# A tile loop's hand-written order: three steps of VectorE and one each of ScalarE and GpSimd change places

## The chip, the cores and the metric
One core of one Trainium2 chip. The metric is the device time of one execution in microseconds (us), as the median of several. Engines are named as in the profile: PE is TensorE's matmul, PEld its weight load, DVE is VectorE, ACT is ScalarE, POOL is GpSimd, SP is SyncE, which only issues DMAs here.

## The reference, cut to what matters
The reference is a transformer block on x of 2 batches x 1024 tokens x 512 columns in float32. Its first half is linear attention, its second a mixture of experts with a shared network.

```
h = layernorm(x) * (1 + ca) + sa
q, k, v, g = h @ Wq.T + bq, h @ Wk.T + bk, h @ Wv.T + bv, sigmoid(h @ Wg.T + bg)
q, k = elu(rope(q)) + 1, elu(rope(k)) + 1          # 16 heads of 32, rope by sin/cos tables
per chunk of 64 tokens: S += k^T v; Z += sum k; out = g * (q S) / (q Z + 1e-6)
x = x + ga * (out @ Wo.T + bo)
h = layernorm(x) * (1 + cb) + sb                   # then router, experts, shared network
```

The change touches the first half alone.

## The kernel before, in words
The attention half works on 16 tiles of 128 tokens (8 in each batch, the batches taken in turn). It is a software pipeline: step n handles five tiles at once, each at another stage. A function that is called with (j, b) and a lag d works on tile n - d, where n = 2j + b. In step n:

- tile n+2: `mean1` (DVE: bn_stats at line 666, bn_aggr at 669), `root1` (POOL: 431, 433) and `norm1` (DVE: 681 and 686) make the first layernorm.
- tile n+1: `hT_turn` (PE, 809) transposes the normalized rows into PSUM bank 0, `hT_high` (ACT, 507) casts them to the high half and `hT_low` (DVE, 711) subtracts for the low half. Every product is made of three passes over such halves (line 99), so the k product of the next step needs `hT_low`.
- tile n: the k, v, q and g products on PE (12 matmuls of 128x512 each); `k_evict` (638), `q_evict` (674), `v_evict` (649) and `g_evict` (729) on DVE; rope as `cosine` on DVE (600), `sine` on POOL (416) and their sum `rotated` on DVE (610); `exponential` on ACT (481, 483); `features` on DVE (632).
- tile n-1: `chunk_states(half)` on PE (848), `running_state(half)` on DVE (621, two instructions), `block_diagonal` on POOL (408), `numerators` on PE (918) and `output` on DVE (736 to 749). `chunk_states(1)` writes the PSUM that `running_state(0)` of the same step reads, and waits for it.
- tile n-2: the o product on PE, `scaled_bias` (POOL, 424), `residual` (DVE: 693, 700, 702, 706), `root2` (POOL: 440, 442), `norm2` (DVE: 717, 724).
- tile n-3: `h2T_turn` (PE), `h2T_high` (ACT), `h2T_low` (DVE), router, stores.

Each engine runs its own instruction stream in the order in which its `step` function lists the calls; semaphores join the streams. No planner is there: the order is written by hand. PE's order in a step is k product, `chunk_states(0)`, `h2T_turn`, v product, `chunk_states(1)`, oT transpose, router, q product, qT transpose, o product, `hT_turn`, g product, `numerators`. Steps run from n = -2 to 18; those from 4 to 13 are a device loop of two steps a turn. DVE's preparation of modulation vectors and split weights stands ahead of step -2, between steps -1 and 0, and between steps 1 and 2. SP's order in a step is the load of x for tile n+2, the stores of x2 and h2, the load of x for the residual, the store of h2T.

Waits that matter here, all by semaphores: `hT_high` waits for `hT_turn`; `hT_turn` waits for `q_evict` and for `norm1` of the step before; `h2T_turn` of step n+1 waits for `norm2` of step n; the v product waits for `g_evict` of the step before; `norm1`'s second instruction waits for `root1`, `norm2`'s second for `root2`.

Of the kernel before, what the change touches and what calls it, by code (L numbers as in the profile page):

```python
# [40 lines left out]
def lag(j, b, d):  # L41

    return j + (b - d) // 2, (b - d) % 2


def real(j, b, d):

    return not isinstance(j, int) or 0 <= 2 * j + b - d < NT
# [124 lines left out]
def attention(nc, io, scr):  # L173

    with ExitStack() as ctx:
# [129 lines left out]
        with nc.Block() as block:  # L305
# [85 lines left out]
            @block.gpsimd  # L391
            def _(pool):
                pool.memset(ident[:], 0.0).then_inc(const_ready, 1)
                pool.memset(minus_half[:], -0.5).then_inc(const_ready, 1)
                for i in range(2):
                    pool.memset(v_buf[i][:, :, P:SW], 1.0).then_inc(const_ready, 1)
                    pool.memset(state[i][:, 1], 0.0).then_inc(const_ready, 1)
                pool.wait_ge(const_ready, 6)
                pool.affine_select(out=ident[:], in_=ident[:], compare_op=ALU.not_equal, fill=1.0, base=0,
                                   pattern=[[-1, P]], channel_multiplier=1).then_inc(const_ready, 1)  # L400

                def block_diagonal(j, b, half):

                    jl, bl = lag(j, b, 1)
                    groups = slice(2 * half, 2 * half + 2)
                    wait_tile(pool, state_done, j, b, 1, 4, 2 * half + 2)
                    wait_tile(pool, n_mm, j, b, 2)
                    pool.tensor_tensor(blocks[:, :, groups, :], state[bl][:, :, groups, :],  # L408
                                       group_mask[:].unsqueeze(1).unsqueeze(1).broadcast_to((P, 2, 2, SW)),
                                       ALU.mult).then_inc(blocks_done, 1)  # L410

                def sine(j, b, n):
                    wait_tile(pool, (q_out if n == "q" else k_out), j, b)
                    wait_tile(pool, rope_done[n], j, b, 1)
                    pool.sem_inc(waited_pool, 1)
                    pool.tensor_tensor(t2[:, qk[n]].rearrange("p (h e) -> p h e", e=DK),  # L416
                                       y[:, qk[n]].rearrange("p (h e) -> p h e", e=DK),
                                       sin_t[:, j, :].unsqueeze(1).broadcast_to((P, H, DK)),
                                       ALU.mult).then_inc(rope_sin[n], 1)

                def scaled_bias(j, b):
                    jl, bl = lag(j, b, 2)
                    pool.wait_ge(xres_in[bl], 16 * (jl + 1))
                    pool.tensor_tensor(xres[bl][:], xres[bl][:], mod["gabo"][:, bl, :], ALU.add)\
                        .then_inc(xg_done, 1)

                def root1(j, b):
                    jn, bn = lag(j, b, -2)
                    wait_tile(pool, mv1_done, j, b, -2)
                    pool.sem_inc(waited_pool, 1)  # L430
                    pool.tensor_scalar(rs1[bn][:, 0:1], mv1[bn][:, 1:2], LN_EPS, None, ALU.add).then_inc(rs1_a, 1)
                    wait_tile(pool, rs1_a, j, b, -2)
                    pool.tensor_tensor(rs1[bn][:, 1:2], rs1[bn][:, 0:1], minus_half[:], ALU.pow)\
                        .then_inc(rs1_done, 1)

                def root2(j, b):
                    jl, bl = lag(j, b, 2)
                    wait_tile(pool, mv2_done, j, b, 2)
                    pool.sem_inc(waited_pool, 1)
                    pool.tensor_scalar(rs2[bl][:, 0:1], mv2[bl][:, 1:2], LN_EPS, None, ALU.add).then_inc(rs2_a, 1)  # L440
                    wait_tile(pool, rs2_a, j, b, 2)
                    pool.tensor_tensor(rs2[bl][:, 1:2], rs2[bl][:, 0:1], minus_half[:], ALU.pow)\
                        .then_inc(rs2_done, 1)

                def step(j, b):
                    if real(j, b, 0):
                        sine(j, b, "k")
                    if real(j, b, 1):
                        block_diagonal(j, b, 0)
                    if real(j, b, 2):  # L450
                        scaled_bias(j, b)
                    if real(j, b, 1):
                        block_diagonal(j, b, 1)
                    if real(j, b, -2):
                        root1(j, b)
                    if real(j, b, 0):
                        sine(j, b, "q")
                    if real(j, b, 2):
                        root2(j, b)

                run_steps(pool, step)

            @block.scalar
            def _(act):
# [33 lines left out]
                def qT_copy(j, b):  # L498
                    wait_tile(act, qT_mm, j, b, 1)
                    wait_tile(act, n_mm, j, b, 2)  # L500
                    nc.scalar.copy(qT[:], bank[3][:].rearrange("p (g t) -> p g t", g=NG)).then_inc(qT_done, 1)

                def hT_high(j, b):
                    jn, bn = lag(j, b, -1)
                    wait_tile(act, hT_mm, j, b, -1)
                    wait_tile(act, g_mm, j, b, 1)
                    nc.scalar.copy(hT[bn][:, 0], bank[0][:].rearrange("p (c t) -> p c t", c=KC)).then_inc(hT_hi, 1)
# [5 lines left out]
                def step(j, b):  # L513
                    if real(j, b, 3):
                        h2T_high(j, b)
                    if real(j, b, 0):
                        exponential(j, b, "k")
                    if real(j, b, 2):
                        oT_high(j, b)
                    if real(j, b, 1):  # L520
                        qT_copy(j, b)
                    if real(j, b, 0):
                        exponential(j, b, "q")
                    if real(j, b, -1):
                        hT_high(j, b)
                    if real(j, b, 0):
                        tanh(j, b)

# [9 lines left out]
            def _(dve):  # L538
# [124 lines left out]
                def mean1(j, b):  # L663
                    jn, bn = lag(j, b, -2)
                    dve.wait_ge(x_in[bn], 16 * (jn + 1))
                    nc.vector.bn_stats(st1[:], xin[bn]).then_inc(st1_done, 1)
                    wait_tile(dve, st1_done, j, b, -2)
                    dve.sem_inc(waited_dve, 1)
                    nc.vector.bn_aggr(mv1[bn][:], st1[:]).then_inc(mv1_done, 1)
# [84 lines left out]
                def step(j, b):  # L754
                    if real(j, b, 0):
                        k_evict(j, b)
                        cosine(j, b, "k")
                    if real(j, b, 1):
                        running_state(j, b, 0)
                    if real(j, b, 3):  # L760
                        h2T_low(j, b)
                    if real(j, b, 0):
                        rotated(j, b, "k")
                        v_evict(j, b)
                    if real(j, b, 1):
                        running_state(j, b, 1)
                    if real(j, b, 0):
                        features(j, b, "k")
                    if real(j, b, 2):
                        oT_low(j, b)  # L770
                    if real(j, b, 3):
                        logits_copy(j, b)
                    if real(j, b, -2):
                        mean1(j, b)
                    if real(j, b, 0):
                        q_evict(j, b)
                        cosine(j, b, "q")
                    if real(j, b, -2):
                        norm1(j, b)
                    if real(j, b, 0):  # L780
                        rotated(j, b, "q")
                    if real(j, b, 2):
                        residual(j, b)
                    if real(j, b, 0):
                        features(j, b, "q")
                    if real(j, b, -1):
                        hT_low(j, b)
                    if real(j, b, 2):
                        norm2(j, b)
                    if real(j, b, 0):  # L790
                        g_evict(j, b)
                    if real(j, b, 1):
                        output(j, b)
# [972 lines left out]
```

## Time and profile before

| what | value |
|---|---|
| time of the kernel, median of 3 runs | 948.89 us (948.68 to 949.92) |
| the profiled execution's own time | 948.81 us |
| its span | 946.9 us |
| mean granted TensorE clock | 0.966 of full speed |
| PE busy | 876.4 us, 93% |
| DVE busy | 531.4 us, 56% |
| POOL busy | 238.7 us, 25% |
| ACT busy | 202.3 us, 21% |

The span is the time between the first and last instruction that the profile holds; the execution's own time is 1.9 us longer. The attention half takes about the first 423 us of the span, the experts the rest. The busy shares are means over both halves; in the attention half DVE is far busier than its 56%.

### The profile page before, as it was taken

How to read it: one execution, taken by the hardware profiler on the slowest of the kernel's cores; microseconds unless marked ns; L12 is line 12 of the kernel's file. 1: busy time of each engine (PE TensorE's matmuls, PEld its weight loads, DVE VectorE, ACT ScalarE, POOL GpSimd, SP SyncE). 2: the span in 40 equal slices, each digit the busy share in tenths (PEclk: the TensorE clock that was granted, in tenths of full speed). 3: DMA queues.
4: the chain of work that ended last, by engine and by line, in shares of the span. 5: the costliest groups of instructions: out<-in, count | busy, mean ns of one | idle time of the engine just before them, and what ended most of it. 6: DMA issues, size and time to landing. Idle time of an engine off the chain costs nothing.

```text
span 946.9 us, 12129 instructions
## 1 busy us (share of the span) xinstructions
PE 876.4 (93%) x4416; PEld 639.2 (68%) x4416; DVE 531.4 (56%) x893; ACT 202.3 (21%) x349; POOL 238.7 (25%) x221
## 2 busy tenths in 40 slices
PE   4579899999999999688999999999999999999996
PEld 1256677777777778566777576677577676666674
DVE  3867999899999987646652232222233222232357
ACT  2221222222222222124111221211222111121110
POOL 0112554444445544300001212222120231121100
PEclk9789999999999999877999999999999999999998
DMA  8800222122221211549237877887786894892574
GB/s 299 290 28 1 89 92 78 66 66 72 72 88 67 89 56 56 178 152 403 94 90 258 301 226 252 269 277 250 249 275 233 296 312 168 294 288 73 176 248 178
DMA packets 65131, 166.82 MB, mean 176 GB/s; under 512 B 12352, under 2 KB 12992, under 8 KB 64448
## 3 DMA queue, kind: packets, MB, share of 16 engines
q1 hardware_dynamic: 51328, 121.94, 36.6%
q10 hardware_dynamic: 8640, 31.46, 9.0%
q0 software_dynamic: 5120, 12.85, 5.7%
q8 instruction: 27, 0.44, 0.2%
q14 instruction: 16, 0.13, 0.0%
HBM read 140.25 MB, written 25.97 MB: 176 GB/s over the span
## 4 chain that ended last, share of the span: by engine, by line
PE 49%; DVE 4%; ACT 1%; issue 1%; DMA 1%; ACTq 0%; DVEq 0%
PE psum L99 34%; PE psum L1643 8%; PE psum L1663 5%; PE psum L1629 1%; DVE acc L1400 1%; DMA rows<-in_ws 1%; PE psum L1651 1%; DVE rows L1369 0%; ACT area L1275 0%; DVE area L1374 0%; DVE acc L1394 0%; DVE acc L1386 0%; DVE top_i L1439 0%; DVE wx_dn L1450 0%; DVE acc L1382 0%
## 5 line engine op out<-in xcount | busy, mean ns | idle before, releaser
L99 PE MATMUL psum<-area 128*128 128x512 f32 x1056 | 258.2, 400 | 8.7 <-DVE area L1374 6.8
L99 PEld LDWEIGHTS psum<-area 128*128 128x128 f32 x1056 | 198.7, 192 | 64.5 <-issue 23.8
L99 PE MATMUL psum<-area,hT 128*128 128x512 f32 x768 | 198.3, 407 | 11.6 <-DVE hT L711 10.7
L99 PEld LDWEIGHTS psum<-area,hT 128*128 128x128 f32 x768 | 142.3, 192 | 47.3 <-DVE hT L711 13.9
L99 PE MATMUL psum<-tokens,area 128*128 128x512 f32 x528 | 127.6, 395 | 0.4 <-DVE acc L1382 0.4
L1242 POOL DMA_INDIRECT x_scratch<-ye,row_of_slot x32 | 45.8, 1430 | 313.1 <-DVE ye L1416 220.6
L99 PEld LDWEIGHTS psum<-tokens,area 128*128 128x128 f32 x528 | 97.4, 188 | 25.1 <-issue 5.7
L1369 DVE TENSOR_TENSOR rows<-sil,psum 128x512 f32<-128x512 f32 x44 | 30.2, 687 | 132.5 <-PE psum L99 126.2
L416 POOL TENSOR_TENSOR scratch<-scratch,sin_t 128x512 f32<-128x512 f32 x32 | 53.1, 1660 | 112.4 <-DVE scratch L638 98.5
L1643 PE MATMUL psum<-wx_gu,xs 128*64 128x352 f32 x512 | 79.3, 462 | 0.0
L1386 DVE SCALAR_TENSOR_TENSOR acc<-psum,sig,acc 128x512 f32<-128x512 f32 x48 | 35.6, 749 | 48.2 <-PE psum L99 48.2
L1643 PEld LDWEIGHTS psum<-wx_gu,xs 128*64 128x64 f32 x512 | 35.3, 137 | 39.7 <-issue 39.7
L1268 ACT ACTIVATE sil<-psum 128x512 f32<-128x512 f32 x44 | 26.3, 598 | 137.2 <-PE psum L99 137.2
L1275 ACT CAST area<-rows 128x512 fp32r<-128x512 f32 x44 | 27.2, 619 | 124.6 <-DVE rows L1369 124.6
L408 POOL TENSOR_TENSOR blocks<-state,group_mask 128x528 f32<-128x528 f32 x32 | 48.7, 1521 | 10.9 <-DVE state L621 10.9
L822 PE MATMUL psum<-scratch,c_silu 128*128 128x512 f32 x48 | 27.0, 720 | 23.7 <-DMA scratch<-in_wmod 23.7
L481 ACT ACTIVATE scratch<-scratch 128x512 f32<-128x512 f32 x32 | 20.2, 632 | 129.6 <-DVE scratch L610 129.6
L1374 DVE TENSOR_TENSOR area<-rows,area 128x512 fp32r<-128x512 f32 x44 | 30.5, 692 | 30.2 <-ACT area L1275 30.2
L1408 DVE TENSOR_TENSOR xgu<-xg,psum 128x352 f32<-128x352 f32 x16 | 8.3, 521 | 69.5 <-ACT xg L1292 69.5
L99 PE MATMUL psum<-wo_hi,oT 128*128 128x512 f32 x128 | 46.9, 429 | 0.0
L1663 PE MATMUL psum<-wx_dn,xguT 128*64 128x512 f32 (+1 forms) x192 | 44.8, 601 | 0.0
L610 DVE TENSOR_TENSOR scratch<-scratch 128x512 f32<-128x512 f32 x32 | 36.6, 1145 | 5.1 <-POOL scratch L416 5.1
(147 smaller groups left out, 1010.8 us busy)
## 6 DMA issues: line engine op xcount, KB each, us to landing
wx_gu<-in_wg_x SPq DMA_DIRECT2D x32, 704.0 KB, 7.1
wx_gu<-in_wu_x SPq DMA_DIRECT2D x32, 704.0 KB, 9.2
wx_dn<-in_wd_x SPq DMA_DIRECT2D x32, 512.0 KB, 5.2
tokens<-h2T_scratch ACTq DMA_DIRECT2D x6, 2048.0 KB, 9.9
area<-h2T_scratch ACTq DMA_DIRECT2D x6, 2048.0 KB, 9.8
h2T_scratch<-h2T SPq DMA_DIRECT2D x16, 512.0 KB, 2.9
scratch<-in_wmod SPq DMA_DIRECT2D x6, 1024.0 KB, 6.1
wx_dn<-in_wd_x SPq DMA_DIRECT2D x32, 192.0 KB, 6.2
```

Source lines behind the costliest of these rows:

```text
L99: last = nc.tensor.matmul(out, l, r, start=start and n == 0, stop=stop and n == len(passes) - 1)
L408: pool.tensor_tensor(blocks[:, :, groups, :], state[bl][:, :, groups, :], group_mask[:].unsqueeze(1).unsqueeze(1).broadcast_to((P, 2, 2, SW)),
L416: pool.tensor_tensor(t2[:, qk[n]].rearrange("p (h e) -> p h e", e=DK), y[:, qk[n]].rearrange("p (h e) -> p h e", e=DK), sin_t[:, j, :].uns ...
L610: nc.vector.tensor_tensor(pairs(y), pairs(t1), pairs(t2)[:, :, ::-1], ALU.add)\
L822: last = nc.tensor.matmul(bank[2][:] if n == "gb" else mod_bank[m % 4], c_silu[:, c].rearrange("p b m -> p (b m)"), stage[slot[n]][:, c * ...
L1242: pool.indirect_dma_start(x2_rows, bass.IndirectOffsetOnAxis(row_of_slot[:, e:e + 1], 0), ye[h * CAP:(h + 1) * CAP, :], None, compute_op=A ...
L1275: nc.scalar.copy(guT[c][:, 0], gu).then_inc(gu_hi, 1)
L1369: v.tensor_tensor(gu, sil[:], pair[c][1][:], ALU.mult).then_inc(gu_done, 1)
L1374: v.tensor_tensor(guT[c][:, 1], gu, raw(guT[c][:, 0]), ALU.subtract).then_inc(gu_lo, 1)
L1386: v.scalar_tensor_tensor(acc[:, i], down_bank(u, r)[:], sig[:, i:i + 1], acc[:, i], ALU.mult, ALU.add)\
L1643: last = nc.tensor.matmul(ps[half, 0:F], xs[:, c, half], wx_gu[:, p % 2, h, n * XGU + c * F:n * XGU + (c + 1) * F], start=c == 0, stop=c = ...
L1663: last = nc.tensor.matmul(psY[half, :], xguT[0:k, c, half], wx_dn[0:k, h, c * D:(c + 1) * D], start=c == 0, stop=c == FX - 1)
```

## The change
Nothing is added or removed: the same instructions with the same operands and the same waits stand in another order on three engines.

- POOL: `sine` of q comes before `root1` instead of after it.
- ACT: `hT_high` comes before `exponential` of q instead of after it.
- DVE: `mean1` goes from ahead of `q_evict` to behind `cosine` of q; `norm1` from ahead of `rotated` of q to behind `hT_low`; `hT_low` from behind `features` of q to directly behind `rotated` of q, so ahead of `norm1`, `residual` and `features` of q.

```
@@ pool step @@
                         block_diagonal(j, b, 1)
+                    if real(j, b, 0):
+                        sine(j, b, "q")
                     if real(j, b, -2):
                         root1(j, b)
-                    if real(j, b, 0):
-                        sine(j, b, "q")
@@ scalar step @@
                         qT_copy(j, b)
+                    if real(j, b, -1):
+                        hT_high(j, b)
                     if real(j, b, 0):
                         exponential(j, b, "q")
-                    if real(j, b, -1):
-                        hT_high(j, b)
@@ vector step @@
                         logits_copy(j, b)
-                    if real(j, b, -2):
-                        mean1(j, b)
                     if real(j, b, 0):
                         q_evict(j, b)
                         cosine(j, b, "q")
                     if real(j, b, -2):
-                        norm1(j, b)
+                        mean1(j, b)
                     if real(j, b, 0):
                         rotated(j, b, "q")
+                    if real(j, b, -1):
+                        hT_low(j, b)
+                    if real(j, b, -2):
+                        norm1(j, b)
                     if real(j, b, 2):
                         residual(j, b)
                     if real(j, b, 0):
                         features(j, b, "q")
-                    if real(j, b, -1):
-                        hT_low(j, b)
                     if real(j, b, 2):
                         norm2(j, b)
```

## Rows read from the trace of the kernel before

**Rows 1.** Windows of 20 us: busy us by engine, PE clock, DMA share, GB/s.
```profile
220.00:240.00 20.00, 19.19 (x118) 15.50 (x115) 18.24 (x32) 4.91 (x9) 9.98 (x9) 1.00 0.18 64
```
**Rows 2.** Waits of PE, then DVE, 100 to 340 us: total, times, longest.
```profile
PE psum L99 <- DVE hT L711: 8.2, 11, 0.8
...
DVE scratch L674 <- PE psum L99: 10.6, 11, 1.0
```
**Rows 3.** Timeline, one step of the loop: start, us, engine, line [idle before <-releaser].
```profile
250.43 0.69 DVE L674 TENSOR_TENSOR scratch<-psum,bias_q 128x512 f32<-128x512 f32 x1 [1.02 <-PE psum L99]
...
251.33 1.66 POOL L416 TENSOR_TENSOR scratch<-scratch,sin_t 128x512 f32<-128x512 f32 x1 [0.85 <-DVE scratch L674]
...
251.76 1.78 DVE L681 SCALAR_TENSOR_TENSOR xhat<-rows,mv,mod_ca 128x512 f32<-128x512 f32 x1
...
253.46 0.63 PE L809 MATMUL psum<-ident,rows 128*128 128x128 f32 x4
...
254.85 0.68 DVE L693 TENSOR_TENSOR proj<-psum,mod_ga 128x512 f32<-128x512 f32 x1
...
257.31 0.69 DVE L632 SCALAR_TENSOR_TENSOR scratch<-scratch 128x512 f32<-128x512 f32 x1
257.92 0.68 DVE L711 TENSOR_TENSOR hT<-psum,hT 128x512 fp32r<-128x512 f32 x1
...
258.65 3.07 PE L99 MATMUL psum<-area,hT 128*128 128x512 f32 x12 [0.70 <-DVE hT L711]
...
259.29 0.75 DVE L724 SCALAR_TENSOR_TENSOR h_both<-proj,rs,mod_sb 128x512 f32<-128x512 f32 x1
...
263.70 0.89 DVE L621 TENSOR_TENSOR state<-psum,state 128x264 f32<-128x264 f32 x2
...
265.79 0.72 PE L848 MATMUL psum<-v,scratch 64*128 64x132 f32 x8
...
271.36 0.69 DVE L674 TENSOR_TENSOR scratch<-psum,bias_q 128x512 f32<-128x512 f32 x1 [0.91 <-PE psum L99]
```
**Rows 4.** Timeline of DVE: the q evictions of steps 2, 14 and 15.
```profile
103.62 0.69 DVE L674 TENSOR_TENSOR scratch<-psum,bias_q 128x512 f32<-128x512 f32 x1
...
355.34 0.69 DVE L674 TENSOR_TENSOR scratch<-psum,bias_q 128x512 f32<-128x512 f32 x1 [1.97 <-PE psum L99]
...
375.50 0.69 DVE L674 TENSOR_TENSOR scratch<-psum,bias_q 128x512 f32<-128x512 f32 x1 [2.31 <-PE psum L99]
```
**Rows 5.** Timeline, step -1: the first transpose and the low half behind it.
```profile
38.06 0.63 PE L809 MATMUL psum<-ident,rows 128*128 128x128 f32 x4
...
39.34 0.69 DVE L711 TENSOR_TENSOR hT<-psum,hT 128x512 fp32r<-128x512 f32 x1 [1.29 <-ACT hT L507]
```
**Rows 6.** Timeline, step -2: norm1's first instruction, begun with POOL idle.
```profile
32.38 0.75 DVE L681 SCALAR_TENSOR_TENSOR xhat<-rows,mv,mod_ca 128x512 f32<-128x512 f32 x1
```
**Rows 7.** Timeline, step 15: norm2 with no hT_low between it and features.
```profile
381.84 0.75 DVE L717 SCALAR_TENSOR_TENSOR proj<-x,mv,mod_cb 128x512 f32<-128x512 f32 x1
382.09 0.92 POOL L442 TENSOR_TENSOR rs<-rs,minus_half 128x1 f32<-128x1 f32 x1
...
383.12 0.75 DVE L724 SCALAR_TENSOR_TENSOR h_both<-proj,rs,mod_sb 128x512 f32<-128x512 f32 x1 [0.53 <-DVE proj L717]
```
**Rows 8.** Timeline, step 2: running_state(0), chunk_states(1) and the q product.
```profile
96.89 0.89 DVE L621 TENSOR_TENSOR state<-psum,state 128x264 f32<-128x264 f32 x2
...
97.92 0.94 PE L848 MATMUL psum<-v,scratch 64*128 64x132 f32 x8 [2.26 <-DVE state L621]
...
99.58 4.00 PE L99 MATMUL psum<-area,hT 128*128 128x512 f32 x12
```
**Rows 9.** Timeline of DVE, steps 0 and 1.
```profile
60.58 0.69 DVE L666 BATCH_NORM_STATS2 st<-rows 128x6 f32<-128x512 f32 x1
...
61.51 0.66 DVE L674 TENSOR_TENSOR scratch<-psum,bias_q 128x512 f32<-128x512 f32 x1
...
87.60 0.69 DVE L632 SCALAR_TENSOR_TENSOR scratch<-scratch 128x512 f32<-128x512 f32 x1 [1.36 <-ACT scratch L483]
```

More of the change, by code:

```diff
@@ L453, in step @@
                         block_diagonal(j, b, 1)
+                    if real(j, b, 0):
+                        sine(j, b, "q")
                     if real(j, b, -2):
                         root1(j, b)
-                    if real(j, b, 0):
-                        sine(j, b, "q")
                     if real(j, b, 2):
@@ L521, in step @@
                         qT_copy(j, b)
+                    if real(j, b, -1):
+                        hT_high(j, b)
                     if real(j, b, 0):
                         exponential(j, b, "q")
-                    if real(j, b, -1):
-                        hT_high(j, b)
                     if real(j, b, 0):
@@ L772, in step @@
                         logits_copy(j, b)
-                    if real(j, b, -2):
-                        mean1(j, b)
                     if real(j, b, 0):
@@ L778, in step @@
                     if real(j, b, -2):
-                        norm1(j, b)
+                        mean1(j, b)
                     if real(j, b, 0):
                         rotated(j, b, "q")
+                    if real(j, b, -1):
+                        hT_low(j, b)
+                    if real(j, b, -2):
+                        norm1(j, b)
                     if real(j, b, 2):
@@ L785, in step @@
                         features(j, b, "q")
-                    if real(j, b, -1):
-                        hT_low(j, b)
                     if real(j, b, 2):
```

## The prediction
> **What bounds the kernel now.** I read the windows of 20 us first, because the page's busy shares mix two halves and only the attention half changes. In a window in the middle of the tile loop PE is busy 19.19 of 20 us at a granted clock of 1.00, DVE 18.24, POOL 9.98 and ACT 4.91 [rows 1]. So PE is nearly the bound, and DVE comes close behind. The waits say where the rest of PE's time goes: between 100 and 340 us it waited for one thing only, `hT_low`, 11 times for 8.2 us in all; DVE's largest wait is `q_evict` for the q product, 10.6 us in 11 times [rows 2]. The two are one loop: q product, `q_evict`, DVE's list down to `hT_low`, then PE's k product and all that follows up to the next q product.
>
> The timeline gives its length. I call the start of `q_evict` T. One step takes 271.36 - 250.43 = 20.93 us [rows 3]; over the steps 2 to 13 the mean is (355.34 - 103.62) / 12 = 20.98 us. Step 14 has no norm1, PE waits for nothing in it, and it takes 375.50 - 355.34 = 20.16 us [rows 4]. So if the wait for `hT_low` vanished and nothing took its place, a step would gain 0.82 us. The question is what takes its place.
>
> **The change, where it gains.** `hT_low` stands now behind norm1, residual and features, at T + 7.49 [rows 3]. After the change it waits for `hT_high` alone. `hT_turn` ends at 253.46 + 0.63, T + 3.66 [rows 3]; from the end of a transpose to the start of the low half, ACT's cast included, is 39.34 - 38.69 = 0.65 us [rows 5]. So `hT_low` starts at T + 4.31 and ends at T + 4.99, and PE, which is free at 258.65 - 0.70 = T + 7.52 [rows 3], no longer waits for it.
>
> norm1's first instruction takes 1.78 us now, begun while POOL runs `sine` [rows 3], and 0.75 us when POOL is idle [rows 6]. Behind `hT_low` it starts near T + 4.9, and `sine` ends at T + 2.56, so it costs 0.75. DVE works 1.03 us less. DVE also has `mean1` no longer ahead of `q_evict`; in the loop that was hidden, since DVE waited another 1.02 us there, and it is hidden again in the wait for `sine`.
>
> **Where it loses.** All that stood before `hT_low` now stands behind it, and it has readers too. The latest is the running state: `chunk_states(1)` on PE waits for `running_state(0)`, which DVE reaches only after norm1, residual, features, norm2, g's eviction, `output`, and k's eviction and cosine. The chain, from T:
>
> - `hT_low` starts at 4.31; its slot is 0.60 (0.68 less the 0.08 by which the next instruction starts before its end, as 257.31 + 0.69 against 257.92).
> - norm1, two of 0.75 less 0.08: 1.42 [rows 3, 6].
> - residual, 257.31 - 254.85 = 2.46; features, 0.61 [rows 3].
> - norm2 up to its second instruction: 383.12 - 381.84 = 1.28 [rows 7]. This is the one cost that the loop does not show now. There `hT_low` lies between features and norm2 and gives `root2` its time. Without it, norm2's first instruction begins before POOL's second, which then takes 0.92 us instead of 0.57, and norm2's second waits 0.53 us. Step 15, which has no hT_low, already runs in the new order.
> - from there to `running_state(0)`: 263.70 - 259.29 = 4.41, and its two instructions 0.89 [rows 3].
> - its end at 97.78 to PE's start at 97.92: 0.14 [rows 8].
>
> Sum: 4.31 + 0.60 + 1.42 + 2.46 + 0.61 + 1.28 + 4.41 + 0.89 + 0.14 = 16.12. PE asks for it at T + 7.52 + (265.79 - 258.65) = T + 14.66, so it waits 1.46 us there where it waited 0.70 to 0.8 for `hT_low`. From `chunk_states(1)` to the next `q_evict` is 271.36 - 265.79 = 5.57 [rows 3]. New step: 21.69 us, 0.71 more than 20.98. Twelve steps (2 to 13): +8.5 us.
>
> Of the price of `root2` under norm2, the row shows POOL's instruction ending 0.42 us after DVE's two-input instruction ends. The Trainium skill (SBUF — State Buffer, Who interferes with whom) has a VectorE instruction with two SBUF inputs and a GpSimd one that reads SBUF fully block each other, for the whole instruction. By the letter of it POOL would need its full 0.57 us after 382.59, norm2's second would start 0.15 us later, and twelve steps would add 1.8 us, giving 958.4. I go by the row.
>
> **What is hidden.** Each reader of a delayed result must be looked at. norm2's end, T + 11.43, is asked for by `h2T_turn`, which PE reaches after the k product and `chunk_states(0)`, 3.07 and 0.72 us [rows 3], at about T + 11.2; g's eviction ends at T + 12.0 and the v product asks about then. Both waits, some 0.3 us together, lie ahead of `chunk_states(1)` in PE's order and so inside the 1.46, not beside it. On POOL root1 now follows `sine`: from T + 2.56, at the blocked 0.92 for each of two, it is done by T + 4.4, and norm1's second instruction asks at T + 5.7. On ACT the q exponentials now follow `hT_high`, from T + 4.3; features ask at T + 8.8, and ACT is busy a quarter of the time [rows 1]. If either cover went, DVE would lose the overshoot one for one. No moved call issues a DMA itself. SP's load of x waits for norm1 of a tile whose rows were read two steps before, 40 us of cover; its stores of x2 and h2 and the residual's load move with `residual` and `norm2`, about 1.3 to 2 us later in the step, and are read a step later.
>
> **The first and last steps.** In step -1 norm1 of tile 1 was done while DVE would otherwise wait for `hT_high`, and 1.29 us of wait were left [rows 5]. It now comes after `hT_low`, ahead of the modulation work on which the first products wait: +1.42. In step 0 `mean1` stood ahead of a q eviction whose product was long done: 61.51 - 60.58 = -0.93 [rows 9]. In step 1 DVE waited 1.36 us for the exponentials ahead of features [rows 9], and now fills that with `hT_low` and norm1. Old, from q's eviction to g's: 3.82 to `rotated`, 0.69, 1.36, then features and `hT_low`, 7.08. New: `rotated` at 2.66 when `sine` is there, then 0.61, 0.60, 1.42, 0.61, so 5.90: -1.2. Together -0.7, between -2 and +1.4 if the steps' gains go elsewhere. In step 14, without norm1, the chain ends at 14.70 against 14.66 asked: 0. In step 15 nothing moves. The experts' half shifts as it is.
>
> Net: +8.5 - 0.7 = +7.8 on the profiled 948.8, which is 0.1 below the median: 956.7 us.
>
> **The rivals.**
> A. `root2` is not held up under norm2, as when POOL gets in first. Then 0.92 becomes 0.57, norm2's spacing about 0.93, and a step 21.34: +4.3 - 0.7, 952.5. For it: in every loop step now it takes 0.57; against: that is beside `hT_low`, which reads PSUM. Chance 0.13.
> B. Faster: the state sum is there when PE asks. One place decides, `chunk_states(1)`: at T + 14.66 or before, a step takes 20.16, 12 x 0.82 less: 938.3. The break-even is T + 15.41, 0.71 us earlier than my sum. For it: DVE is relieved of 1.03 us a step and has idle time [rows 1]; against: that idle lies ahead of `hT_low` and ahead of `q_evict`, not in the chain. It takes a gap or two in the chain that I count and that closes. Chance 0.10.
> C. The chain is shorter by just that 0.7 and the new wait only replaces the old, within 0.2% of before. Chance 0.07.
> D. TensorE's clock. Behind the wait of 2.26 us in step 2 the q product took 4.00 us [rows 8], against 3.07 for a product in the loop, where PE waits 0.70 [rows 3] at clock 1.00 [rows 1]. If 1.46 us did the same each step, 5.57 would become about 7.3: 12 x 1.7 more, 977; the q product alone, 968. Chance 0.06.
> My forecast has 0.64.
>
> **The numbers.** What this kernel's measurement can tell from no change is about 0.2%, 1.9 us. Predicted 956.7. The range is 951 to 960: down to rival A with the first steps at their best, up to the full blocking and the first steps at their worst; it leaves out B, C and D and a little of the forecast, about 2 in 10. Faster 0.10 (B), same 0.07 (C), slower 0.83 (the forecast, A, D).
>
> **What would show it.** In the waits of PE between 100 and 340 us, `hT_low` gone and the state of line 621 in its place, 11 or 12 times about 1.1 to 1.5 us, with `norm2` (line 724) at a few tenths. Line 681 at 0.75 us; POOL's line 442 at 0.92; DVE idle about 1 us before line 711 for ACT, about 0.5 before line 724. Steps of 21.7 us between q evictions. Steps of 20.2 us with no state wait would make the prediction wrong outright; steps of 21.3 with line 442 at 0.57 would mean A; a window clock below 1.00 would mean D.

## The result: 1.2% slower, by the forecast chain and a clock that the forecast had nearly ruled out

The changed kernel takes 960.3 us (median of 4 runs, 958.5 to 964.4) against 949.2 us for the kernel before (median of 4 runs, of which the table ahead of the prediction has three): ratio 1.0119, 95% interval 1.0097 to 1.0140. The direction and the mechanism were forecast; the time lies 0.3 us above the stated range and 3.6 above the predicted 956.7. The profiled execution took 961.51 us with a span of 959.1, 12.2 more than before.

The waits of PE and of DVE in the tile loop, to be read beside [rows 2] (who waited for what: total us, times, longest):

```profile
PE psum L848 <- DVE state L621: 9.2, 11, 0.9
PE psum L809 <- DVE h_both L724: 4.3, 11, 0.5
```
```profile
DVE hT L711 <- ACT hT L507: 10.6, 11, 1.0
DVE h_both L724 <- DVE proj L717: 4.6, 9, 0.5
DVE scratch L610 <- POOL scratch L416: 3.5, 11, 0.3
```

PE's wait for `hT_low` is gone, and 13.5 us of waits for the running state and for norm2 stand where 8.2 stood. DVE has three new holes. The one before line 724 makes the chain to the running state longer. The one before line 711 lies beside work of PE and ScalarE that the chain runs through, so nothing fills it, and the one before line 610 is over before ScalarE's cast is done. For line 724 the view names line 717, which had been done for 0.5 us; in the timeline below POOL's line 442 ends at 265.65 + 0.93 = 266.58, and line 724 starts at 266.66.

One step of the timeline of the changed kernel, which answers to [rows 3]:

```profile
255.94 0.69 DVE L674 TENSOR_TENSOR scratch<-psum,bias_q 128x512 f32<-128x512 f32 x1 [0.74 <-PE psum L99]
...
256.84 1.67 POOL L416 TENSOR_TENSOR scratch<-scratch,sin_t 128x512 f32<-128x512 f32 x1 [1.16 <-DVE scratch L674]
...
258.61 0.69 DVE L610 TENSOR_TENSOR scratch<-scratch 128x512 f32<-128x512 f32 x1 [0.31 <-POOL scratch L416]
...
259.66 0.58 ACT L507 CAST hT<-psum 128x512 fp32r<-128x512 f32 x1 [2.70 <-PE psum L809]
...
260.27 0.69 DVE L711 TENSOR_TENSOR hT<-psum,hT 128x512 fp32r<-128x512 f32 x1 [0.97 <-ACT hT L507]
...
260.88 0.74 DVE L681 SCALAR_TENSOR_TENSOR xhat<-rows,mv,mod_ca 128x512 f32<-128x512 f32 x1
...
264.79 0.69 DVE L632 SCALAR_TENSOR_TENSOR scratch<-scratch 128x512 f32<-128x512 f32 x1
...
265.40 0.75 DVE L717 SCALAR_TENSOR_TENSOR proj<-x,mv,mod_cb 128x512 f32<-128x512 f32 x1
265.65 0.93 POOL L442 TENSOR_TENSOR rs<-rs,minus_half 128x1 f32<-128x1 f32 x1
...
266.66 0.75 DVE L724 SCALAR_TENSOR_TENSOR h_both<-proj,rs,mod_sb 128x512 f32<-128x512 f32 x1 [0.52 <-DVE proj L717]
...
267.47 0.75 PE L809 MATMUL psum<-ident,h_both 128*128 128x128 f32 x4 [0.35 <-DVE h_both L724]
...
271.07 0.89 DVE L621 TENSOR_TENSOR state<-psum,state 128x264 f32<-128x264 f32 x2
...
272.02 0.72 PE L848 MATMUL psum<-v,scratch 64*128 64x132 f32 x8 [0.87 <-DVE state L621]
...
274.67 4.45 PE L99 MATMUL psum<-area,hT 128*128 128x512 f32 x12
...
279.16 0.69 DVE L674 TENSOR_TENSOR scratch<-psum,bias_q 128x512 f32<-128x512 f32 x1 [2.30 <-PE psum L99]
```

With T = 255.94: `hT_low` at T + 4.33 (forecast 4.31), norm1's first instruction at 0.74 us, line 442 at 0.93 us, 1.26 us from line 717 to 724 (1.28), `chunk_states(1)` at T + 16.08 (16.12). Up to there every term is within 0.1 us of the forecast. Then the q product takes 4.45 us, not 3.05, and the step 23.22 us.

The windows show what that is. Columns: us, then busy us (instructions) of PE, PEld, DVE, ACT, POOL, then the granted clock, DMA share and GB/s. First a stretch of 20 us of plain steps (beside [rows 1]):

```profile
180.00:200.00 20.00, 19.09 (x111) 15.11 (x110) 16.91 (x30) 5.10 (x9) 10.46 (x9) 1.00 0.23 79
```

Then the stretch of another slow q product, which began at 229.69 and took 4.59 us, and one of the next, plain step:

```profile
229.60:234.20 4.60, 4.60 (x16) 3.60 (x16) 2.40 (x6) 1.45 (x3) 2.56 (x2) 0.63 0.33 94
251.30:254.40 3.10, 3.10 (x23) 2.83 (x23) 3.07 (x5) 1.74 (x3) 2.76 (x3) 1.00 0.67 254
```

A mean of 0.63 is mostly the lower of the clock's two levels (1.2 GHz of 2.4), and it follows, in this step, PE's wait of 0.89 us for the state and the thin work behind it: eight state matmuls, four transposes, the router's 34-column products. Over the steps 2 to 13 as a whole the granted clock is 0.98 against 1.00 before.

Where the 12.2 us are, from the q evictions of the two profiles:

| stretch | before | after | difference | forecast |
|---|---|---|---|---|
| start to q's eviction of step 2 | 103.62 | 101.34 | -2.3 | -0.7 |
| steps 2 to 13, nine plain ones of 21.65 and the same for the other three | 251.7 | 259.8 | +8.1 | +8.5 |
| steps 3, 7 and 9, each 1.55 more for the clock | | | +4.6 | 0 |
| step 14 | 20.16 | 20.20 | 0 | 0 |
| from there to the end | 571.4 | 573.1 | +1.8 | 0 |

### The profile page after: what moved, and what is told of

Same layout as the page of the kernel before. It is cut to its first block, busy times and chain, and to the rows that moved or that the text cites. A ratio compares the mean times of both kernels' runs of the same rounds, so it can differ in the third digit from the quotient of the medians.

```text
span 959.1 us, 12129 instructions
## 1 busy us (share of the span) xinstructions
PE 884.4 (92%) x4416; PEld 645.3 (67%) x4416; DVE 519.0 (54%) x893; ACT 201.2 (21%) x349; POOL 248.1 (26%) x221
## 4 chain that ended last, share of the span: by engine, by line
PE 48%; DVE 4%; ACT 1%; issue 1%; DMA 1%; ACTq 0%; DVEq 0%
PE psum L99 33%; PE psum L1643 8%; PE psum L1663 5%; PE psum L1629 1%; DVE acc L1400 1%; DMA rows<-in_ws 1%; PE psum L1651 1%; DVE rows L1369 0%; ACT area L1275 0%; DVE area L1374 0%; DVE acc L1394 0%; DVE acc L1386 0%; DVE top_i L1439 0%; DVE wx_dn L1450 0%; DVE acc L1382 0%
## 5 line engine op out<-in xcount | busy, mean ns | idle before, releaser
L99 PE MATMUL psum<-area,hT 128*128 128x512 f32 x768 | 204.2, 417 | 2.1 <-DVE wo_lo L559 2.1
L99 PEld LDWEIGHTS psum<-area,hT 128*128 128x128 f32 x768 | 146.6, 197 | 38.5 <-DVE wo_lo L559 3.0
```

The lines of the kernel that those rows point to most:

```text
L99: last = nc.tensor.matmul(out, l, r, start=start and n == 0, stop=stop and n == len(passes) - 1)
```

## The experiments

Each ran beside the kernel before on the same chip. T is always the start of `q_evict`; a long step is one of the steps 2 to 13 that takes 1.5 us or more over the plain ones of its run. All ratios are to the kernel before, and each median is over 4 to 12 executions. The long steps are counted in one execution, the profiled one, and another execution of the same kernel can have more or fewer.

| run | ratio (95%) | median us | plain step us | long steps of 12 in the profile |
|---|---|---|---|---|
| changed kernel | 1.0119 (1.0097 to 1.0140) | 960.3 | 21.65 | 3 |
| a1 the same again | 1.0115 (1.0100 to 1.0130) | 960.2 | 21.66 | 4 |
| a2 PE filled ahead of the state wait | 1.0083 (1.0070 to 1.0096) | 956.3 | 21.65 | 0 |
| a3 g's eviction first | 1.0005 (0.9992 to 1.0018) | 949.7 | 21.17 | 0 |
| a4 norm1 and g's eviction first | 0.9890 (0.9876 to 0.9905) | 938.3 | 20.16 | 0 |
| b1 norm1 first | 0.9932 (0.9915 to 0.9949) | 942.7 | 20.60 | 0 |
| b2 ScalarE's order of before | 1.0349 (1.0332 to 1.0366) | 982.6 | 22.52 | 7 |
| b3 hT_low late again | 1.0026 (1.0015 to 1.0038) | 952.1 | 21.28 | 0 |
| b4 ScalarE and GpSimd only | 1.0094 (1.0077 to 1.0111) | 958.6 | 21.78 | 0 |
| c1 PE filled ahead of the norm2 wait | 1.0126 (1.0092 to 1.0160) | 962.2 | 21.66 | 3 |
| c2 as a3, with one wait for two | 1.0077 (1.0059 to 1.0095) | 956.5 | 21.16 | 4 |
| c3 a third of a2's filling | 1.0082 (1.0056 to 1.0109) | 955.6 | 21.65 | 0 |
| d1 a2's filling behind the wait | 1.0180 (1.0162 to 1.0198) | 966.2 | 22.35 | 0 |

**a1: the changed kernel again.** No edit.

> The changed kernel once more, unaltered, to see what varies. Theory 1 (order plus clock): every step from 2 to 13 takes 21.66 us, and some of them, another number each execution, 1.55 us more because the q product behind the state wait runs at a lower granted clock (4.45 us instead of 3.05); so the executions spread over 956 to 964 us and the number of long steps in the profiled one tells its time. Theory 2 (the order alone): all steps alike, the spread comes from elsewhere, the same steps are long each time.

The chain repeats to 0.01 us. Its profile has long steps at 3, 7, 9 and 13; the first profile had them at 3, 7 and 9. So both theories were partly off: the number varies, as theory 1 has it, but the same steps come back in these two profiles, as theory 2 has it. The executions spread over 958.7 to 961.1.

**a2: PE filled ahead of the state wait.**

```
                 def chunk_states(j, b, half):
...
+                    if half == 1 and real(j, b, 2) and real(j, b, 0):
+                        for c in range(3):
+                            nc.tensor.matmul(bank[3][:], hT[b][:, 0, c], w_hi["v"][:, c], start=True, stop=True)
                     wait_tile(pe, state_done, j, b, 1, 4, 2 * half)
```

> The changed kernel with three extra matmuls (128x512, of the v product's operands, into bank 3, which the next transpose overwrites) ahead of PE's wait for the running state, 0.7 us of work inside a wait of 0.87. Theory 1 (the waits lower the clock now and then): steps stay at 21.66 us, the wait shrinks to about 0.2, no long steps in 2 to 13, time about 955 to 957 us. Theory 2 (the long steps have nothing to do with PE's idle time): as many long steps as without, 958 to 962 us.

PE's waits:

```profile
PE psum L809 <- DVE h_both L724: 4.3, 11, 0.5
PE psum L851 <- DVE state L621: 1.0, 5, 0.2
```

The state (line 851 in this file) is waited for 5 times, 0.2 us at most; the twelve steps take 21.52 to 21.68 us and none is long. The time is 956.3 us. PE does more work and the kernel is 4 us faster than the changed one; its five executions (954.6 to 957.6) all lie below the eight of the changed kernel (958.5 to 964.4). So the long steps need PE's idle time ahead of `chunk_states(1)`.

**a3: g's eviction first.** This gives `root2` an instruction that reads PSUM to run beside.

```
-                    if real(j, b, 2):
-                        norm2(j, b)
                     if real(j, b, 0):
                         g_evict(j, b)
+                    if real(j, b, 2):
+                        norm2(j, b)
```

> The changed kernel with g's eviction ahead of norm2 on DVE, so that root2 runs beside an instruction that reads PSUM. Theory 1: line 442 on POOL back at 0.57 us, no wait ahead of line 724, the step 0.51 shorter, 21.16 us, the state wait of PE at about 0.4 to 0.9 and h2T_turn's wait gone or about 0.4; 12 steps give -6 us, fewer long steps another -0 to -5: 950 to 954 us. Rival (the norm2 wait is off the path because h2T_turn's wait lies in PE's slack): no change, 960 us.

The timeline of one step, DVE and POOL:

```profile
216.50 0.68 DVE L729 TENSOR_TENSOR th<-psum,bias_g 128x512 f32<-128x512 f32 x1
216.75 0.57 POOL L442 TENSOR_TENSOR rs<-rs,minus_half 128x1 f32<-128x1 f32 x1
217.10 0.74 DVE L717 SCALAR_TENSOR_TENSOR proj<-x,mv,mod_cb 128x512 f32<-128x512 f32 x1
...
217.88 0.75 DVE L724 SCALAR_TENSOR_TENSOR h_both<-proj,rs,mod_sb 128x512 f32<-128x512 f32 x1
```

and the waits of PE:

```profile
PE psum L809 <- DVE h_both L724: 5.6, 11, 0.6
PE psum L848 <- DVE state L621: 3.9, 11, 0.4
```

Line 442 is back at 0.57 us and line 724 follows 0.78 behind 717. The step is 0.48 shorter, and with the state wait down to 0.4 no step is long. Two neighbouring calls exchanged take the whole loss back: 949.7 us, just under the 950 to 954 expected. The loop itself is not back: its step is still 0.19 us longer than the 20.98 of the kernel before, and the steps ahead of step 2 make up for it (step 2's q eviction at 100.80 instead of 103.62). The rival, that norm2's stall lies in slack, is refuted.

**a4: norm1 first and g's eviction first.** a3's edit, and on DVE:

```
                     if real(j, b, 0):
                         rotated(j, b, "q")
-                    if real(j, b, -1):
-                        hT_low(j, b)
                     if real(j, b, -2):
                         norm1(j, b)
+                    if real(j, b, -1):
+                        hT_low(j, b)
                     if real(j, b, 2):
                         residual(j, b)
```

> The changed kernel with norm1 between rotated and hT_low of q (in the hole where DVE waits 0.97 us for hT_high) and g's eviction ahead of norm2. Theory 1: hT_low starts at T + 5.0 instead of 4.31 but norm1's 1.42 behind it is gone, chain 16.12 - 0.73 - 0.51 = 14.9 against 14.66 asked by PE: steps of about 20.4 us, no long steps, 12 x 0.58 less than the kernel before and 1 to 2 less in the first steps: 940 to 943 us, faster than both kernels. Rival (hT_low must come first, that is what the change is about): steps near 21, 948 us.

DVE in one step of it:

```profile
241.66 0.69 DVE L674 TENSOR_TENSOR scratch<-psum,bias_q 128x512 f32<-128x512 f32 x1 [0.78 <-PE psum L99]
...
244.93 0.75 DVE L681 SCALAR_TENSOR_TENSOR xhat<-rows,mv,mod_ca 128x512 f32<-128x512 f32 x1
...
246.38 0.68 DVE L711 TENSOR_TENSOR hT<-psum,hT 128x512 fp32r<-128x512 f32 x1
...
255.24 0.89 DVE L621 TENSOR_TENSOR state<-psum,state 128x264 f32<-128x264 f32 x2
...
261.81 0.69 DVE L674 TENSOR_TENSOR scratch<-psum,bias_q 128x512 f32<-128x512 f32 x1 [0.76 <-PE psum L99]
```

norm1 sits in the hole before `hT_high` comes, `hT_low` starts at T + 4.72, and the state is done at T + 14.47, before PE asks. Between 100 and 340 us PE waits for nothing, and every step takes 20.15 to 20.17 us, as step 14 did before:

```profile
220.00:240.00 20.00, 20.00 (x121) 16.02 (x120) 18.14 (x34) 5.30 (x9) 10.14 (x10) 1.00 0.23 78
```

At 938.3 us it is the fastest of all, 1.1% below the kernel before and just under what I expected.

**b1: norm1 first alone.** a4's edit above without a3's.

> The changed kernel with norm1 ahead of hT_low, g's eviction where it was. Theory 1 (each term of the chain counts by itself): hT_low 0.7 later, but norm1's 1.42 is out of the chain behind it: 15.39 + 5.57 = 20.96 a step, root2's stall of 0.5 still there, PE waiting 0.7 to 0.8 for norm2 and the state; with the first steps' gain of 2 to 3 us and few or no long steps: 946 to 949 us. Rival (norm1 and g_evict only gain together): near 960 us or near 938.

The timeline of one step, with T = 203.12:

```profile
207.85 0.68 DVE L711 TENSOR_TENSOR hT<-psum,hT 128x512 fp32r<-128x512 f32 x1
...
212.78 0.75 DVE L724 SCALAR_TENSOR_TENSOR h_both<-proj,rs,mod_sb 128x512 f32<-128x512 f32 x1 [0.52 <-DVE proj L717]
```

The terms do count one by one, but I mis-sized this one: `hT_low` starts at T + 4.73, not 5.0, so the chain is 1.05 shorter than in the changed kernel, not 0.73. I had let `rotated` begin at T + 2.97, adding its wait of 0.31 to a start that already held it; the rows have T + 2.67. Steps of 20.60, 942.7 us, 3 us faster than expected. a3's half is worth 0.48 and this one 1.05 a step; together they come to 1.49 only because PE's own work of 20.16 us is then the bound.

**b2: ScalarE's order of before.** In ScalarE's step `hT_high` goes back behind `exponential` of q.

> The changed kernel with ScalarE's order of before (exponentials of q ahead of hT_high). Theory 1: hT_high comes after two activations that start when rotated ends, T + 3.7, so ends near T + 5.5; hT_low at 5.5 instead of 4.31; the chain 1.2 longer: steps of 22.9 us, 12 x 1.2 = 14 more: 974 us, more with further long steps (up to 985). Rival (ACT's order costs nothing, it is idle 75% of the time): 960 us.

One step with T = 221.25:

```profile
224.65 0.63 ACT L481 ACTIVATE scratch<-scratch 128x512 f32<-128x512 f32 x1 [2.38 <-DVE scratch L610]
...
226.45 0.69 DVE L711 TENSOR_TENSOR hT<-psum,hT 128x512 fp32r<-128x512 f32 x1 [1.83 <-ACT hT L507]
```

`hT_low` starts at T + 5.20; the plain step is 22.52, 0.87 longer than in the changed kernel (1.2 expected: the same slip of 0.3), and 7 steps are long, 24.1 and once 25.4. ScalarE is idle three quarters of the time and its order is worth 22 us here. The rival is refuted.

PE's waits:

```profile
PE psum L809 <- DVE h_both L724: 12.3, 10, 1.3
PE psum L848 <- DVE state L621: 8.4, 10, 0.9
```

The wait for the state is as long as in the changed kernel, 0.84 us on average, but the one for norm2 ahead of it is 1.2 instead of 0.4, and there are 7 long steps instead of 3 or 4. A longer wait ahead of the v product may thus add to the effect; no run separates that.

**b3: hT_low late again.** In the changed kernel `hT_low` goes back behind `features` of q.

> The changed kernel with hT_low back behind features of q; mean1, norm1, sine and hT_high where the change puts them. Theory 1: norm1 runs at 0.75 but rotated waits for sine first (T + 2.97), so hT_low comes at T + 8.1 instead of 7.49 of the kernel before; PE waits 1.3 to 1.4 us for it and nothing else, root2 is covered again: steps of 21.5 to 21.6, 12 x 0.6 = 7 more than before, less 1 to 2 in the first steps: 953 to 956 us without long steps. Rival (the early hT_low is what cost): 948 us or less.

```profile
PE psum L99 <- DVE hT L711: 11.2, 11, 1.1
```

PE waits for `hT_low` alone, about 1.0 a time. The plain steps alternate between 21.21 and 21.36, mean 21.28, again 0.3 below my figure for the same reason; 952.1 us. So the moves of `mean1`, norm1, `sine` and `hT_high` together cost 0.3 a step without the early `hT_low`; norm1's shorter instruction does not pay, since the wait for `sine` that it used to cover is now a hole. And moving `hT_low` early turns 21.28 into 21.65: it does cost, but only 0.37 a step and the clock.

**b4: ScalarE and GpSimd only.** The kernel before with the change's two smaller parts.

> The kernel before with only ScalarE's and GpSimd's part of the change. Theory 1: sine delays root1 behind it, which VectorE's norm1 then holds up too, so norm1's second instruction waits about 0.8 us; hT_low comes 0.8 later, steps of about 21.8, 12 x 0.8 = 9 to 10 more: 958 us. Rival (these two moves are free, both engines have slack): 949 us.

DVE and then POOL in one step:

```profile
235.09 1.78 DVE L681 SCALAR_TENSOR_TENSOR xhat<-rows,mv,mod_ca 128x512 f32<-128x512 f32 x1
237.69 0.75 DVE L686 SCALAR_TENSOR_TENSOR rows<-xhat,rs,mod_sa 128x512 f32<-128x512 f32 x1 [0.82 <-DVE xhat L681]
```
```profile
236.29 0.66 POOL L431 TENSOR_SCALAR rs<-mv 128x1 f32<-128x1 f32 x1
237.04 0.57 POOL L433 TENSOR_TENSOR rs<-rs,minus_half 128x1 f32<-128x1 f32 x1
```

As expected: `root1` now comes behind `sine` and norm1's second instruction waits 0.82 us for it (line 433 ends at 237.04 + 0.57 = 237.61; the releaser that the row names, line 681, was done at 236.87); steps of 21.78, 958.6 us. Two tiny GpSimd instructions behind a long one cost 1% alone. PE's wait:

```profile
PE psum L99 <- DVE hT L711: 17.5, 11, 1.9
```

PE waits 1.6 us for `hT_low` in each of these steps, the longest wait of any run in the loop, and no step is long.

**c1: PE filled ahead of the norm2 wait.** In `h2T_turn`, ahead of its first wait, one such matmul; the state wait is left alone.

```
+                    if real(j, b, 0):
+                        nc.tensor.matmul(bank[3][:], hT[b][:, 0, 0], w_hi["v"][:, 0], start=True, stop=True)
                     wait_tile(pe, h2_done, j, b, 3)
```

> The changed kernel with one extra matmul (128x512 into bank 3) ahead of PE's wait for norm2 (0.39 us), the state wait of 0.87 left alone. If the wait for the state alone lowers the clock: 3 or 4 long steps (23.2 us) of the 12 as before, 958 to 961 us. If it takes both waits of a step: steps of 21.65, none long, 955 to 957 us.

```profile
PE psum L848 <- DVE state L621: 9.2, 11, 0.9
```

The norm2 wait is gone from the list; 3 steps are long (3, 10 and 12), 962.2 us. The wait for the state alone will do; the short one for norm2 is not needed.

**c2: one wait for two.** a3, with `norm1` moved behind `norm2`. The chain is as long, but norm2 is in time.

```
                     if real(j, b, 2):
                         norm2(j, b)
+                    if real(j, b, -2):
+                        norm1(j, b)
                     if real(j, b, 1):
                         output(j, b)
```

> The changed kernel with g's eviction first and norm1 moved behind norm2: the chain is as long as in the g-first run (21.16 a step), but norm2 is in time for PE, so PE's idle time of about 0.95 us lies in one wait for the state instead of 0.58 and 0.36. If the length of the one wait ahead of the q product counts: some steps of 22.7, 951 to 956 us. If the sum over the step counts: as g first, 948 to 951 us, no long steps.

PE's wait, and two instructions of one long step:

```profile
PE psum L848 <- DVE state L621: 10.2, 11, 1.0
```
```profile
205.57 0.72 PE L848 MATMUL psum<-v,scratch 64*128 64x132 f32 x8 [0.92 <-DVE state L621]
...
208.06 4.59 PE L99 MATMUL psum<-area,hT 128*128 128x512 f32 x12
```

Plain steps of 21.16 as in a3, and yet 956.5 us instead of 949.7. Between the two profiled executions the difference is 7.3 us: 6.2 by the four long steps, 3.0 ahead of step 2's q eviction (103.83 against 100.80), less 1.9 in the other steps and at the end. In the loop the same idle time costs nothing by the clock in two pieces of 0.5 and 0.4, and in one of 0.93 at this place 1.55 us in each of four steps.

**c3: a third of a2's filling.** One matmul instead of three.

> The changed kernel with one extra matmul instead of three ahead of the state wait: about 0.65 us of the 0.87 left. If there is a graded effect: fewer long steps than the 3 or 4, none or 1; time 955 to 959 us. If any wait there will do: 3 or 4 again, 958 to 961 us.

```profile
PE psum L851 <- DVE state L621: 6.5, 11, 0.7
```

A wait of 0.6 us is left and no step of the profiled execution is long; the median is 955.6 us. The profiled execution is the fastest of the four (953.9). Two others took 955.5 and 955.6 at the same mean granted clock of 0.97, but the fourth took 959.3 at 0.962, so long steps in that one are not excluded.

**d1: a2's filling behind the wait.** The three matmuls stand between `chunk_states(1)` and `oT_turn`.

> The changed kernel with the same three extra matmuls (128x512 into bank 3) not ahead of the wait for the state but behind it, after chunk_states(1) and before the oT transpose, so that the wait of 0.87 stays whole and what follows it is less thin. They lie on the path: 0.70 more a step, 22.35 us, 12 to 13 of them, 9 more. If the idle time before decides alone: 3 or 4 steps of about 23.9, 968 to 972 us. If the thin work behind the wait (4 transposes and the router's 34-column matmuls) is needed for the clock to fall: no long steps, 963 to 966 us.

PE in one step (line 936 is the filling):

```profile
229.72 0.72 PE L848 MATMUL psum<-v,scratch 64*128 64x132 f32 x8 [0.89 <-DVE state L621]
230.37 0.97 PE L936 MATMUL psum<-area,hT 128*128 128x512 f32 x3
231.18 0.64 PE L809 MATMUL psum<-ident,scratch 128*128 128x128 f32 x4
```

The wait is whole and the steps of the profiled execution are 22.31 to 22.39, none long. The median, 966.2 us, is just above the 963 to 966 expected for that; the profiled execution is the fastest of its four, 963.9 us. As far as this profile goes, the idle time alone does not lower the clock; it takes the wait and the thin stretch behind it together.

## Why the prediction was right, and where it was wrong

The bound and the loop. PE's wait for `hT_low` is gone; the state took its place at T + 16.08 against 16.12. Right, as was norm2's wait ahead of it: 0.35 us, inside and not beside.

norm1 at 0.75 us. Right: 0.74. In this place it is no gain, as b3 shows: before, the block on line 681 lay over a stretch in which `rotated` would have waited for `sine` anyway. The prediction's sum has this, since it counts from `hT_low`.

`root2` under norm2. Right: 0.93 us on line 442, 0.52 of wait, 0.48 a step by a3. The Trainium skill (SBUF — State Buffer, Who interferes with whom) names the operands by which it goes, two SBUF inputs on VectorE against a GpSimd instruction that reads SBUF; a3 agrees, as beside line 729, which reads PSUM, line 442 takes 0.57. Of the full block, by the letter of which POOL would need its whole 0.57 us after DVE's end, the runs show 0.43 (265.65 + 0.93 - 266.15). By that rule the forecast would have been 958.4, nearer to the measured time, but for a cause that was not there.

The steps. 21.69 forecast, 21.65 measured; 0.3 to 0.5 us too much over twelve. Right.

The first steps. -0.7 forecast, -2.3 measured. Of the difference 1.0 lies ahead of the first `hT_low` (38.35 against 39.34): PE's work ahead of its transpose is the same in both kernels and ended that much earlier. In the runs here `hT_low` first starts between 37.3 and 40.0, so this is within what varies between executions. From step 1's q eviction to step 2's the gain was 1.03 (20.84 against 21.87) where 1.2 was forecast, and the clock hides a part of it: the q product behind step 2's state wait took 4.60 us against 4.00 before. Step 0 took 19.47 instead of 20.24. The rest was not traced further.

The clock. This is the step that failed: the sum has TensorE at its full granted clock in every step of the loop. "If 1.46 us did the same each step, 5.57 would become about 7.3", chance 0.06: I took it as all steps or none, and set none in the sum and in the range. It was 3 of 12 steps in one profile and 4 in the other, at 1.55 us each, against 1.7 forecast: +4.6 to +6.2 us. a2 removes it and reads 956.3 us, where the forecast without the clock was 956.7. That these two agree so closely is luck: the first steps gained 1.6 us more than forecast, and the end lost 1.8 that were not forecast. I had also named the wrong measure, the sum of PE's waits in a step. By c1 and c2 the one wait at `chunk_states(1)`, which was 0.87, is enough, and b4 shows no long step with 1.6 us elsewhere; by b2 a longer wait ahead of it may count too. And the row that rival D was built on, 4.00 us behind a wait of 2.26, decides less than it seemed: in b3 the q product of step 2 took 3.04 us behind the same wait of 2.26.

The range. Its upper end was to hold the full blocking and the first steps at their worst. By the prediction's own terms that is 956.7 + 1.8 + 2.1 = 960.6 (the 2.1 is from -0.7 to +1.4), not 960. It would have held the measured 960.3, but by luck, since neither of the two happened.

The end. "The experts' half shifts as it is": +1.8. Of it 1.3 lie between the state wait of step 16 (397.60 against 387.12) and the norm2 wait of step 17 (413.91 against 402.12), where PE idles 2.45 and 4.85 us in both kernels and the page's clock row falls to 7 tenths. The windows of this stretch, before and after:

```profile
387.12:402.12 15.00, 10.15 (x56) 8.56 (x56) 6.93 (x12) 2.22 (x3) 6.20 (x6) 0.77 0.65 228
```
```profile
397.60:413.91 16.31, 11.46 (x57) 9.64 (x57) 6.94 (x12) 2.11 (x3) 6.20 (x6) 0.70 0.57 210
```

PE does the same work in both and is busy 1.31 us longer, at a granted clock of 0.70 instead of 0.77, so these 1.3 us are the clock too. That the change brought it about is not shown: in the profiles of all runs the stretch from step 15's q eviction to the end is 570.7 to 573.1 us long, in no order that follows the edits.

The other rivals. The faster one (938.3 for steps of 20.16) did not happen, but its time is what a4 reached: the chain can be brought under PE's asking, by another order.

## What to carry to other kernels

When a result is moved forward in an engine's list, everything it jumps over moves back: price the latest reader of each of those, here the running state, not only the reader of the one that moved. Fill an engine's hole (here 0.97 us before the cast arrives) before lengthening the chain behind it, and give a small GpSimd instruction a VectorE neighbour that reads PSUM. And look at what TensorE does right behind a new wait: 0.9 us ahead of transposes and narrow matmuls cost 1.55 us more by the clock in some of the steps, where 1.6 us ahead of a wide product cost only itself.

## What the runs showed of the hardware that I had not expected

The granted clock fell in a loop in which PE is busy 94% of the time, after a wait of 0.87 us, in 3 or 4 of 12 steps, and in both profiles of the changed kernel in the steps 3, 7 and 9. In one profiled execution each it did not with 0.6 us (c3), nor with 0.84 us on average and three wide matmuls behind it (d1), nor with 1.6 us ahead of the k product, itself a wide one (b4). The length of the wait does not decide alone: in step 2, behind a wait of 3.00 us for the state, the q product took 4.60 us in the changed kernel and 3.04 in a3, with the same work between. What picks the steps stays open. The Trainium skill (TensorE: Matmul & The Clock Gate, A second HAM failure mode: psum-queue depth-cycling) tells of a kernel whose frequent short idle times between groups of matmuls make the clock go back and forth (HAM is that page's name for the clock gate); these runs agree, with 0.63 granted over 4.6 us behind 0.89 us of wait.

A wait for a two-instruction chain of 128x1 operands on GpSimd is worth attention by itself: 0.57 or 0.93 us for line 442 by its neighbour alone, 5 to 6 us over the kernel, and 10 together with the long steps that a3 is free of.
